# Four chained graph layers on one core: the node tiles of the two sum layers cut into steps between the pieces of the count products, with shorter bias matmuls and own features added by VectorE

## The chip, the cores and the metric

One Trainium2 chip; the kernel runs on one of its NeuronCores. The metric is the device time of one execution in microseconds, given as the median of three runs. The engines go by their names in the profile: PE (TensorE, matmuls; PEld its weight loads), DVE (VectorE), ACT (ScalarE), POOL (GpSimd), SP (SyncE, which only issues transfers here).

## The reference

Four graph layers run one after the other on 6250 nodes of 128 features and 106250 edges sorted by destination; each is followed by a residual addition and a layer norm.

```python
edge_index = jnp.stack([src, dst])
x = _layernorm(x + _L0_gnn_ref(x, edge_index, edge_type_64, ...))   # attention over incoming edges
x = _layernorm(x + _L1_gnn_ref(x, edge_index, W1a, b1a, W1b, b1b, W2a, b2a, W2b, b2b))
x = _layernorm(x + _L2_gnn_ref(x, weights, roots, biases, edge_index, edge_type_8))   # mean per relation, twice
x = _layernorm(x + _L3_gnn_ref(x, coeff, W, h_bias, loop_weight, src, dst, edge_type_8))

def _gin_conv(h, src, dst, n_nodes, Wa, ba, Wb, bb):      # in _L1_gnn_ref
    agg = jax.ops.segment_sum(h[src], dst, num_segments=n_nodes)
    z = h + agg
    z = jax.nn.relu(z @ Wa + ba)
    return z @ Wb + bb
h = jax.nn.relu(_gin_conv(x, src, dst, n, W1a, b1a, W1b, b1b))
out = _gin_conv(h, src, dst, n, W2a, b2a, W2b, b2b)
```

The two `_gin_conv` are the two sum layers. The relation layers need for each edge the number of edges with its destination and its relation (`cnt`); the kernel counts them during the first sum layer and looks them up during the second.

## The kernel before

The program has six passes over the edges: attention (`GAT`), the two sum layers (`GIN1`, `GIN2`, here **pass 2** and **pass 3**), two relation passes (`RGCN1`, `RGCN2`) and the last layer (`BASIS`). A pass goes through 26 **turns** of 32 chunks of 128 edges. POOL gathers the source rows of a chunk from a table in memory by an indirect transfer (`turn`, line 660; the transfer is line 669), PE multiplies them with a mask of 40 destinations wide (`wo`), and DVE adds the product to a window of `acc`, which holds the sums of all nodes, features on partitions.

In passes 2 and 3 only 16 chunks of a turn are gathered (`gathered`, line 934: two groups of eight chunks, k = 0 and 1). The other 16 go through the **count products**: the first pass has written for them, for each node tile, how often each source stands in each destination window (`links`), and `linked` (line 950) multiplies the features of all 49 tiles, kept in SBUF as three bf16 parts (`xs`), with these counts: 147 matmuls of 160 columns a turn, in six pieces, of which `load_links` (line 555, SP) keeps three loaded. In pass 2 `count` (line 965) counts relations per window into bank 5, and DVE adds them to `acc[0:8, 1]` (`add_counts`). In pass 3 `pick` (line 975) looks the counts up: SP loads the types of eight chunks (`load_types`, three copies at partitions 0, 32 and 64), DVE makes a mask of them (`split_types`, line 1434), PE picks four times a turn, DVE takes the result (`take_pick`, line 1440).

A **node tile** is 512 nodes whose last edge has been added. Tiles 0 to 10 follow one another every two turns (`C` = 2, after `LAG` = 3 turns more), then come tiles of 256 and 384 nodes. `edge_pass` (line 362) writes the order, the same on every engine: in the main loop turn, `node` of tile j, turn, `node_end` of tile j.

```python
for u in range(C):
    T = eng.snap(first + u)
    turn(T, eng.snap(off + T), False)
    for step in node[:1] if u == 0 else ():
        step(j, eng.snap(off + first + 1), eng.snap(first + 1))
for step in node[1:]:
    step(j, eng.snap(off + first + C), eng.snap(first + C))
```

Each engine runs its list in order. `node` on PE (line 1017) turns the own features into bank 2 (12 bf16 matmuls, line 1046), in pass 2 spreads the counts onto three partition sets (line 1052), multiplies with the first layer's weights (1055), and for each 128 nodes adds the bias as a float matmul of one row (1062), in pass 3 the old features through the identity (1064), and the second layer (1065). Between these DVE adds the own features (1611) and ACT applies bias and relu (769). In pass 2 DVE makes three bf16 parts of the counts (1615 to 1625); in pass 3 it normalises the rows (1633 to 1646). `node_end` clears the tile's sums (1663), makes the bf16 parts of the new features in pass 2 (1670, 1673), and in pass 3 transposes the normed rows (1103) and makes the table for the eight relations: for each 128 nodes two matmuls of 512 columns into banks 0 and 1 (1110, 1112), copied out by ACT (827) and DVE (1679). Banks 0 and 1 are also those of the gathered products, bank 3 that of the rows.

`STEPS` names what each engine counts off in a tile; `after(..., name)` waits for such a step. `taken` counts added groups of gathered products, `links_added` added link windows, `counts_added` added count windows.

## Time and profile before

| | us |
|---|---|
| median of 3 runs (6480.94 to 6487.7) | 6485.49 |
| the profiled execution, its own time | 6492.54 |
| its span, first to last instruction | 6490.8 |
| pass 1, to about | 1602 |
| pass 2, 1602 to 2313 | 711 |
| pass 3, 2313 to 3291 | 978 |
| relation passes, 3291 to 5420 | 2129 |
| last pass, 5420 to 6490 | 1070 |
| PE busy, of the span | 3850.2 (59%) |
| POOL busy, of the span | 4000.1 (62%) |
| DVE busy, of the span | 2344.7 (36%) |

The page gives busy time for each engine; a view of windows splits it by stage, with the clock granted to TensorE as a share of its full speed. The timeline shows instructions in order, neighbours of one line merged (x12 is twelve of them): start, length, engine, line, operation, written tile and read tiles, shapes, and in brackets how long the engine had been idle before and what ended that. Ends of matmuls are modelled, so neighbours overlap somewhat.

### The profile page before, as it was taken

To read this page: it belongs to the slowest core of one execution; us is meant where nothing else is said; L and a number is where in the kernel's file an instruction comes from. 1 tells how busy PE (TensorE), PEld (TensorE's weight loads), DVE (VectorE), ACT (ScalarE), POOL (GpSimd) and SP (SyncE) were. 2 spreads that over 40 slices of the span, in tenths; PEclk is the share of its full clock that TensorE was granted. 3 is DMA by queue.
4 is the path that set the end of the run, shared out by engine and by line. 5 is a ranking of instruction groups with operands and counts; after the bars stand their busy time and mean duration, and the time that the engine had idled before them with its cause. 6 is when DMAs were issued, how large, how long until landed. Compare 5 with 4: busy or idle time off the path is not lost. (4 is left out here: it accounts for less than half of the span.)

```text
span 6490.8 us, 76286 instructions
## 1 busy us (share of the span) xinstructions
PE 3850.2 (59%) x21855; PEld 2951.2 (45%) x21856; DVE 2344.7 (36%) x6655; ACT 525.9 (8%) x909; POOL 4000.1 (62%) x4168
## 2 busy tenths in 40 slices
PE   5666666666888867777744554453444443444444
PEld 4443434344777766665533333333333333333333
DVE  6766666665333344444421111121111112122222
ACT  2212122212000000000000000000000000000000
POOL 4555455553655544344357777767777776777776
PEclk8767667767877777777755555555555555555555
DMA  4222222222544444444422222222222221222221
GB/s 111 80 69 83 68 77 73 75 72 80 133 124 127 122 141 117 120 127 131 118 63 66 79 78 78 79 87 54 56 56 56 56 56 48 55 56 56 56 56 53
DMA packets 443479, 534.26 MB, mean 82 GB/s; under 512 B 132494, under 2 KB 357263, under 8 KB 443335
## 3 DMA queue, kind: packets, MB, share of 16 engines
q0 software_dynamic: 133920, 276.53, 16.1%
q1 hardware_dynamic: 230983, 133.99, 7.9%
q10 hardware_dynamic: 78432, 122.26, 5.3%
q14 instruction: 108, 0.88, 0.0%
q8 instruction: 36, 0.59, 0.0%
HBM read 409.35 MB, written 124.17 MB: 82 GB/s over the span
## 5 line engine op out<-in xcount | busy, mean ns | idle before, releaser
L669 POOL DMA_INDIRECT msgs<-table_rel,idx x1664 | 1583.8, 952 | 590.8 <-issue 590.5
L921 PE MATMUL bank<-wo,msgs 128*128 128x40 f32 x4992 | 1139.6, 413 | 1150.8 <-DMA msgs<-table_rel,idx 810.5
L921 PEld LDWEIGHTS bank<-wo,msgs 128*128 128x128 f32 x4992 | 1085.2, 327 | 1230.0 <-DMA msgs<-table_rel,idx 730.8
L669 POOL DMA_INDIRECT msgs<-table_gin,idx x832 | 796.7, 958 | 891.0 <-DMA idx<-src_i 565.9
L669 POOL DMA_INDIRECT msgs<-table,idx x832 | 821.2, 987 | 718.9 <-DMA idx<-src_i 421.9
L669 POOL DMA_INDIRECT msgs<-table_basis,idx x832 | 793.8, 954 | 271.5 <-issue 270.0
L919 PE MATMUL bank<-wo,msgs 128*128 128x80 f32 x1664 | 403.8, 429 | 552.5 <-DMA msgs<-table_basis,idx 383.5
L1362 DVE TENSOR_TENSOR acc<-acc,bank 128x40 f32 x624 | 122.8, 197 | 1490.9 <-PE bank L921 1449.1
L919 PEld LDWEIGHTS bank<-wo,msgs 128*128 128x128 f32 x1664 | 367.8, 329 | 589.2 <-DMA msgs<-table_basis,idx 353.1
L961 PE MATMUL bank<-msgs,xs 128*128 128x160 bf16 x5148 | 476.5, 263 | 48.9 <-DMA msgs<-links 24.0
L961 PEld LDWEIGHTS bank<-msgs,xs 128*128 128x128 bf16 x5148 | 450.7, 113 | 61.2 <-issue 35.0
L1336 DVE TENSOR_SCALAR late<-late 128x1000 bf16<-128x1000 f16 (+1 forms) x832 | 381.1, 492 | 200.5 <-PE bank L896 197.8
L895 PE MATMUL bank<-late 128*128 128x500 bf16 (+1 forms) x832 | 349.5, 420 | 141.2 <-ACT wo L729 90.0
L896 PE MATMUL bank<-late 128*128 128x500 bf16 (+1 forms) x832 | 345.3, 415 | 0.0
L1360 DVE TENSOR_TENSOR acc<-acc,bank 128x80 f32 x208 | 49.6, 239 | 714.6 <-PE bank L919 693.5
L895 PEld LDWEIGHTS bank<-late 128*128 128x128 bf16 x832 | 88.1, 106 | 365.7 <-DVE late L1336 280.6
L961 PE MATMUL bank<-link_third,xs 128*128 128x160 bf16 x2496 | 213.3, 248 | 63.0 <-DMA link_third<-links 63.0
L943 PE MATMUL bank<-wo,msgs 128*128 128x40 f32 x1664 | 218.0, 293 | 34.3 <-DMA msgs<-table_gin,idx 17.5
L961 PEld LDWEIGHTS bank<-link_third,xs 128*128 128x128 bf16 x2496 | 198.5, 106 | 67.4 <-issue 67.4
L943 PEld LDWEIGHTS bank<-wo,msgs 128*128 128x128 f32 x1664 | 210.9, 205 | 37.5 <-issue 18.8
L729 ACT ACTIVATE wo<-bank 128x500 bf16<-128x500 f32 x208 | 120.5, 579 | 910.7 <-PE bank L896 910.7
L905 PE MATMUL bank<-ident,gm 128*1 128x128 f32 x104 | 26.2, 346 | 229.5 <-DVE gm L1546 229.5
(230 smaller groups left out, 3977.0 us busy)
## 6 DMA issues: line engine op xcount, KB each, us to landing
msgs<-links SPq DMA_DIRECT2D x156, 320.0 KB
link_third<-links SPq DMA_DIRECT2D x104, 320.0 KB
msgs<-table_rel,idx POOLq DMA_INDIRECT x1664, 2.5
links<-wo ACTq DMA_DIRECT2D x104, 250.0 KB, 2.1
table_rel<-stage ACTq DMA_DIRECT2D x50, 512.0 KB, 3.0
links<-wo ACTq DMA_DIRECT2D x104, 240.0 KB
table_rel<-late ACTq DMA_DIRECT2D x48, 512.0 KB, 3.1
msgs<-links SPq DMA_DIRECT2D x52, 360.0 KB
```

The costliest lines, as they stand in the source:

```text
L669: pool.indirect_dma_start(out=msgs[k][:, c, 0:width], out_offset=None, in_=tables[p], in_offset=bass.IndirectOffsetOnAxis(ap=idx[k][:, c:c ...
L729: nc.scalar.activation(out_[:, 0:m], bank[left][:, 0:m], ACT.Copy).then_inc(cleared, 1)
L895: pe.matmul(bank[left][:, 0:m], low_hot[u % 2][:, c, :], hot[:, 0:m], **st)
L896: pe.matmul(bank[right][:, 0:width - m], low_hot[u % 2][:, c, :], hot[:, m:width], **st).then_inc(pos_used, 1)
L905: pe.matmul(bank[7][0:1, 0:P], gm[:, k:k + 1], ident[:], start=True, stop=True).then_inc(gmax_t, 1)
L919: m = pe.matmul(o.rearrange("p (a w) -> p a w", a=2), msgs[k][:, c, 0:D], wo[k][:, :, c, :], **st)
L921: m = pe.matmul(o[:, 0:W], msgs[k][:, c, 0:D], wo[k][:, 0, c, :], **st)
L943: m = pe.matmul(bank[k][:, q * W:(q + 1) * W], msgs[k][:, c, 0:D], wo[k][:, 0, c, :], start=c % QUAD == 0, stop=c % QUAD == QUAD - 1)
L961: m = pe.matmul(out_, xs[:, n, k, :], link_in[i % 3][:, :, (n - TP[i]) * W:(n - TP[i] + 1) * W], start=n + k == 0, stop=n == TILES - 1 and ...
L1336: vec.tensor_scalar(pos_ring[i % 3][:, 0:end - first], count_row[:, first:end], pos[:, at:at + 1], None, ALU.is_equal).then_inc(pos_ready, 1)
L1360: m = vec.tensor_tensor(acc[:, :, win], acc[:, :, win], o.rearrange("p (a w) -> p a w", a=2), ALU.add)
L1362: m = vec.tensor_tensor(acc[:, 0, win], acc[:, 0, win], o[:, 0:W], ALU.add)
```

## The change

The sum layers get an order of their own, `gin_pass`. A node tile's work no longer stands between turns but is handed into the turn that follows: `turn` calls `at(name, stage)` at fixed places, and there a step of `gin_steps` is run if this turn has a tile. The first of a pair of turns carries "node", the second "end". The last two tiles' ends, and all of the last tile, stay whole between or after turns. Further:

- pass 2's count matrix has two sets of the relations (partitions 0 and 32), so 40 rows instead of 8, and the counts are cut to two bf16 parts from `acc`, not three through a spreading matmul; count additions stand between the link additions (`add_linked`), and PE's `count` ahead of the second gathered group;
- the row biases are bf16 in three parts (`b_parts`), one matmul of three rows;
- in pass 3 DVE adds the old features (new step "sum"); two type loads instead of three; the wide tables go through banks 2 and 3 (in `RGCN1` too, where PE now waits for both ACT copies of a tile).

```diff
+        def gin_pass(eng, p, needed, off, turn, sweep, steps=None, ...):
+            def run(T, kind=None, tile_=None, first=False):
+                t = eng.snap(off + T)
+                def at(name, stage):
+                    if steps and name == kind:
+                        steps(kind, stage, tile_[0], t, T, *tile_[1:])
+                turn(T, t, first, at)
...
+            with eng.Fori(int(apart), LAG + 1) as T:
+                run(T)
+            with eng.Fori(0, FULL - 1) as j:
+                first = eng.snap(j * C + (LAG + 1))
+                for u in range(C):
+                    run(eng.snap(first + u), {0: "node", 1: "end"}.get(u), (j,))
+            after = (FULL - 1) * C + LAG + 1
+            run(after, "node", (FULL - 1,))
...
+            whole("end", FULL - 1, eng.snap(off + (NB - 1)), NB - 1)
+            run(NB - 1, "node", TAIL_TILES[0])
...
+            whole("end", TAIL_TILES[0][0], eng.snap(off + NB), NB, *TAIL_TILES[0][1:])
+            for kind in ("node", "end"):
+                whole(kind, TAIL_TILES[1][0], eng.snap(off + NB), NB, *TAIL_TILES[1][1:])
@@ PE @@
-                        m = pe.matmul(bank[5][0:NREL, q * W:(q + 1) * W], oe_b[:, c, :], hot_b[:, c, :],
+                        m = pe.matmul(bank[5][0:SETS, q * W:(q + 1) * W], oe_b[:, c, :], hot_b[:, c, :],
-                def gin_turn(T, r, _):
+                def gin_turn(T, r, _, at):
+                    at("node", 0)
                     if p == GIN1:
                         linked(T, (0, 1, 2))
+                        at("node", 1)
                         gathered(T, 0, r, landed_before)
-                        linked(T, (3, 4, 5))
+                        linked(T, (3,))
+                        at("node", 2)
+                        linked(T, (4, 5))
+                        count(u)
                         gathered(T, 1, r, landed_before)
-                        count(u)
                     if p == GIN2:
+                        at("end", 0)
                         linked(T, (0,))
+                        at("end", 1)
                         pick(T, 0, u)
-                        linked(T, (1, 2))
+                        linked(T, (1,))
+                        at("end", 2)
+                        linked(T, (2,))
+                        at("node", 1)
                         gathered(T, 0, r, landed_before)
                         pick(T, 1, u)
+                        at("end", 3)
                         linked(T, (3,))
+                        at("node", 2)
                         pick(T, 2, u)
+                        at("end", 4)
                         linked(T, (4, 5))
+                def wide_tables(i, k, *place):
+                    if k == 0:
+                        pe.wait_ge(a, pe.snap(i * KA + KA))
+                    if k < m:
...
+                    if k == m - 1:
+                        pe.wait_ge(s["lo_taken"], rows0 + m)
+                        pe.wait_ge(s["hi_taken"], rows0 + m)
@@ DVE @@
+                        if p == GIN1:
+                            if q == 0:
+                                dve.wait_ge(counted, u + 1)
+                            for h in range(2):
+                                add_count(h * GQ + q, fc[h][q], u)
-                def gin_turn(T, r, _):
+                def gin_turn(T, r, _, at):
+                    at("node", 0)
                     gather_hot(T, 0, r)
                     if p == GIN1:
+                        at("node", 1)
                         make_count_hot(T, u)
+                        at("end", 0)
                         add_gathered(0, T, 0, r, True)
+                        at("end", 1)
-                        add_linked(T, r)
+                        add_linked(T, r, u)
                         add_gathered(1, T, 0, r, True)
-                        add_counts(T, u)
                     if p == GIN2:
                         split_types(0, u)
                         vec.tensor_tensor(hot_b[:, 0:G, :], *hot_of(G, cols), ALU.is_equal)
+                        at("end", 0)
+                        at("end", 1)
                         take_pick(T, 0, u, wo[0][:, 0, 0:GH, :])
                         split_types(1, u)
+                        at("end", 2)
                         add_gathered(0, T, 0, r, True)
                         take_pick(T, 1, u, wo[1][:, 0, 0:GH, :])
                         split_types(2, u)
+                        at("end", 3)
+                        at("node", 1)
                         take_pick(T, 2, u, hot_b[:, 0:GH, :])
                         split_types(3, u)
+                        at("end", 4)
+                def gin_steps(kind, stage, i, t, done, *place):
...
+                        cut = part(3, n).bitcast(BF16)[:, 0:n]
+                        vec.tensor_copy(cut[0:SETS], acc[0:SETS, 1, cols]).then_inc(v, 1)
+                        vec.tensor_tensor(counts[32:32 + NREL, cols], acc[32:32 + NREL, 1, cols], cut[32:32 + NREL],
+                                          ALU.subtract).then_inc(v, 1)
+                        vec.tensor_copy(counts[0:NREL, cols], cut[0:NREL]).then_inc(v, 1)
...
+                        vec.tensor_tensor(source[:, 0:m, :], by_tile(3)[:, 0:m, :], source[:, 0:m, :], ALU.add).then_inc(v, 1)
+                        normed(i, m, va, aa, source, rows)
+                def take_wide(i, k, *place):
...
+                    vec.tensor_copy(stage[b][:, 512:1024], bank[3][:]).then_inc(s["hi_taken"], 1)
```

In the order of instructions, PE in pass 2's main loop, before, behind the 12 own-feature matmuls (`acc,spread` is the spreading of counts, `b_row,ones` the bias, `m_sb,work` a layer's weights with the tile, `msgs,xs` and `link_third,xs` pieces of the count products, `wo,msgs` gathered chunks):

```order
L1052 MATMUL bank<-acc,spread 72x512
L1031 REGISTER_ALU
L1055 MATMUL bank<-work,m_sb 128x512
L1062 MATMUL bank<-b_row,ones 128x128
L1065 MATMUL bank<-m_sb,work 128x128
...
L961 MATMUL bank<-msgs,xs 128x160 x48
L961 MATMUL bank<-link_third,xs 128x160 x24
```

With the change:

```order
L1013 MATMUL bank<-msgs,xs 128x160 x48
L1013 MATMUL bank<-link_third,xs 128x160 x24
L1087 REGISTER_ALU
L1099 MATMUL bank<-work,m_sb 128x512
L988 ISA
L989 ISA
L993 ISA
L995 MATMUL bank<-wo,msgs 128x40 x8
L1010 REGISTER_ALU
L1013 MATMUL bank<-msgs,xs 128x160 x27
L1103 MATMUL bank<-b_parts,ones_b 128x128
L1104 MATMUL bank<-m_sb,work 128x128
```

Three pieces now stand between the own features and the first layer, and a gathered group and a fourth piece between the first layer and the rows; the spreading is gone.

PE in pass 3's second turn of a pair, with the change (`ident,work` the transposes, `late,work` the wide tables, `acc,work` a pick):

```order
L1111 MATMUL bank<-ident,work 128x128 x4
L1007 ISA
L1010 ISA
L1013 MATMUL bank<-msgs,xs 128x160 x24
L1120 REGISTER_ALU
L1124 MATMUL bank<-late,work 128x512
L1126 MATMUL bank<-late,work 128x512
L360 ISA
L360 TENSOR_LOAD base_i
L1032 ISA
L1035 ISA
L1035 MATMUL bank<-acc,work 128x40 x4
```

Before, the transposes were followed by all eight wide matmuls; now the first pair stands behind the first link piece, the second behind the second, the third ahead of the fourth and the last ahead of the fifth.

DVE in pass 3's first turn of a pair, with the change, from the third split of types (1539) over the tile's rows to the third `take_pick` (1545):

```order
L1539 TENSOR_TENSOR work<-work,bank 40x1024
L1625 TENSOR_TENSOR work<-bank,work 128x512
L1662 BN_STATS stats<-work 128x6 x4
L1667 BN_AGGR mv<-stats 128x2 x4
L1670 RECIPROCAL rstd<-sd 128x4
L1675 TENSOR_SCALAR work<-work,mv,rstd 128x128 x4
L1545 TENSOR_TENSOR wo<-wo,bank 128x320
```

Before, the normalisation stood between two turns, with no split or pick waiting behind it; the addition (1625) is new on DVE.

## Rows read from the trace of the kernel before

**Rows 1.** Windows, passes 2 and 3: PE, PEld, DVE, ACT, POOL; clock, DMA share, GB/s
```profile
1602.00:2313.00 711.00, 587.77 (x5881) 516.56 (x5881) 229.63 (x654) 31.80 (x52) 400.90 (x416) 0.76 0.46 123
2313.00:3291.00 978.00, 736.50 (x6198) 590.28 (x6198) 412.66 (x940) 55.21 (x101) 395.77 (x416) 0.78 0.44 127
```

**Rows 2.** Timeline of TensorE (start us, us, instruction, [idle before <-releaser]): tiles 0, 10
```profile
1694.64 1.80 PE L1046 MATMUL bank<-ident_b,xs 128*128 128x128 bf16 x12 [4.56 <-DVE acc L1431]
2234.69 1.73 PE L1046 MATMUL bank<-ident_b,xs 128*128 128x128 bf16 x12 [4.67 <-DVE acc L1431]
2425.57 1.71 PE L1046 MATMUL bank<-ident_b,xs 128*128 128x128 bf16 x12 [1.62 <-DVE acc L1387]
3176.67 1.74 PE L1046 MATMUL bank<-ident_b,xs 128*128 128x128 bf16 x12 [1.13 <-DVE acc L1387]
```

**Rows 3.** Timeline of TensorE around one node tile of pass 2
```profile
1850.27 0.97 PE L971 MATMUL bank<-wo 128*8 128x40 bf16 x32
1855.91 1.73 PE L1046 MATMUL bank<-ident_b,xs 128*128 128x128 bf16 x12 [4.66 <-DVE acc L1431]
1859.47 2.08 PE L1055 MATMUL bank<-work,m_sb 128*128 128x512 f32 x2
1862.33 0.79 PE L1062 MATMUL bank<-b_row,ones 1*128 1x128 f32 x2 [0.78 <-ACT work L769]
...
1867.97 5.93 PE L961 MATMUL bank<-msgs,xs 128*128 128x160 bf16 x48
```

**Rows 4.** Timeline of TensorE, the two turns behind that tile
```profile
1875.40 1.92 PE L943 MATMUL bank<-wo,msgs 128*128 128x40 f32 x16
...
1885.98 3.49 PE L961 MATMUL bank<-msgs,xs 128*128 128x160 bf16 x48 [0.82 <-issue]
...
1893.75 3.63 PE L943 MATMUL bank<-wo,msgs 128*128 128x40 f32 x16 [2.61 <-DVE wo L1410]
```

**Rows 5.** Timeline, first turns of pass 2: TensorE, and gathers of GpSimd
```profile
1630.59 5.17 PE L961 MATMUL bank<-msgs,xs 128*128 128x160 bf16 x48
...
1686.99 1.93 PE L943 MATMUL bank<-wo,msgs 128*128 128x40 f32 x8 [3.62 <-DMA msgs<-table_gin,idx]
1688.85 1.23 PE L971 MATMUL bank<-wo 128*8 128x40 bf16 x32
...
1691.28 0.95 POOL L669 DMA_INDIRECT msgs<-table_gin,idx  x1 [0.31 <-issue]
```

**Rows 6.** Timeline of TensorE, node part and first turn of a tile, pass 3
```profile
2801.34 1.71 PE L1046 MATMUL bank<-ident_b,xs 128*128 128x128 bf16 x12 [1.17 <-DVE acc L1387]
...
2814.21 3.41 PE L961 MATMUL bank<-msgs,xs 128*128 128x160 bf16 x24
2820.51 0.45 PE L983 MATMUL bank<-acc,work 72*128 x8 [2.89 <-DVE work L1438]
...
2831.61 0.40 PE L983 MATMUL bank<-acc,work 72*128 x8 [1.32 <-DVE work L1438]
...
2836.11 1.82 PE L961 MATMUL bank<-link_third,xs 128*128 128x160 bf16 x24 [2.38 <-DMA link_third<-links]
```

**Rows 7.** The same, end part of the tile and next turn's start
```profile
2840.93 0.65 PE L1103 MATMUL bank<-ident,work 128*128 128x128 f32 x4 [1.05 <-issue]
...
2846.80 1.13 PE L1112 MATMUL bank<-late,work 128*128 128x512 f32 x2
...
2853.30 1.83 PE L961 MATMUL bank<-msgs,xs 128*128 128x160 bf16 x24 [1.57 <-DVE late L1679]
```

**Rows 8.** Timeline of VectorE, pass 3: type splits, normalised rows, wide copy
```profile
2390.70 1.22 DVE L1438 TENSOR_TENSOR work<-work,bank 72x1024 bf16<-72x1024 int32 x1
...
2395.08 1.22 DVE L1438 TENSOR_TENSOR work<-work,bank 72x1024 bf16<-72x1024 int32 x1 [1.27 <-DMA work<-et_flat]
...
2816.46 1.37 DVE L1646 TENSOR_SCALAR work<-bank,mv,rstd 128x128 f32<-128x128 f32 x4
...
2849.87 0.69 DVE L1679 COPY late<-bank 128x512 f32<-128x512 f32 x1 [1.22 <-PE bank L1112]
```

More of the change, by code:

```diff
@@ L63 @@
           ["flat", "std", "xhi", "xmid"], ["lin", "den", "rows"]),
-    GIN1: (["zin", "hi", "rest", "mid", "low", "midrows", "lowrows", "zero", "xrest", "xlow"],
-           ["hidden", "rows", "xhi", "xmid"], ["own", "counts", "lin", "rows"]),
-    GIN2: (["zin", "stats", "aggr", "rstd", "out", "zero"], ["hidden", "std", "store", "keep"],
+    GIN1: (["zin", "hi", "mid", "hirows", "zero", "xrest", "xlow"],
+           ["hidden", "rows", "xhi", "xmid"], ["own", "lin", "rows"]),
+    GIN2: (["zin", "sum", "stats", "aggr", "rstd", "out", "zero"], ["hidden", "std", "store", "keep"],
            ["own", "lin", "rows", "back"]),
@@ L422, in edge_pass @@
                 return
-            if apart:
-                turn(0, eng.snap(off + 0), True)
-            with eng.Fori(int(apart), LAG) as T:
+            with eng.Fori(0, LAG) as T:
                 turn(T, eng.snap(off + T), False)
@@ L547, in load_types @@
                         sp.wait_ge(types_hot, sp.snap(u * 4 + g))
-                        for first in (0, 32, 64):
+                        for first in (0, 32):
                             sp.dma_start(types[first:first + NREL, :],
@@ L630, in _, with steps @@
                     fetch(0, TURN // P)
-                node = {GAT: (next_rows, nothing, nothing), GIN2: (nothing, next_rows)}.get(p, ())
+                def steps(kind, stage, i, t, done, *place):
+                    if kind == "end" and stage == 0:
+                        next_rows(i, t, done, *place)
                 if p in GINS:
-                    edge_pass(sp, p, needed, off, gin_turn, node, sweep=gin_sweep, apart=True)
+                    gin_pass(sp, p, needed, off, gin_turn, gin_sweep, steps if p == GIN2 else None, apart=True)
                 else:
-                    edge_pass(sp, p, needed, off, turn, node)
+                    edge_pass(sp, p, needed, off, turn, (next_rows, nothing, nothing) if p == GAT else ())
             sp.wait_ge(S[BASIS]["rows_stored"], 16 * NT)
```

321 lines of the change are left out of this document (198 added, 123 removed).

## The prediction, made before the change was run

> **What bounds the kernel now.** I read the busy times by stage first [rows 1]. The change touches passes 2 and 3, the two sum layers. In neither is one engine full: TensorE (PE) is busy 83% and 75% of the time, GpSimd (POOL) 56% and 40%, VectorE (DVE) 32% and 42%. What costs is waiting between engines. The starts of the own-feature matmuls give the beat [rows 2]: ten node tiles take 540.05 us in pass 2 and 751.10 us in pass 3, so 54.0 and 75.1 us for a tile with its two turns.
>
> Then the timeline of PE around one tile of pass 2 [rows 3]. The count matmuls end at 1851.24, the next link matmul starts at 1867.97: 16.7 us, against 0.8 us between two turns with no tile between them [rows 4]. Of the 16.7, 4.66 is a wait for VectorE's eight count additions and 0.78 a wait for ScalarE; the rest is PE's own: 1.7 own features and 1.9 spreading up to 1859.47, 2.1 first layer, 5.6 for four pairs of bias and row matmuls (0.70 each). The stop costs again behind it: the 48 link matmuls after it take 5.93 us and the same 48 in the next turn 3.49. That is the lower and the upper of PE's two levels (1.2 and 2.4 GHz); the mean granted clock of the pass is 0.76 [rows 1]. The tile's second half, on DVE alone, makes `gather_hot` late in the next turn: PE idles 2.61 us and gathers at the low clock, 3.63 us for 1.92 [rows 4].
>
> **What would bound pass 2 next** is in its first turns, which have no tiles [rows 5]. POOL issues a gather every 1.25 us, 0.95 busy and 0.30 issue; 16 a turn are 20.1 us. PE waits 3.62 us for landed messages there, and three turns (1630.59 to 1690.08) take 59.5 us, 19.8 each. That floor does not move.
>
> In pass 3 a tile's two turns are cut by a node part (2800.18 to 2814.21, 14.0 us) and an end part (2839.88 to 2853.30, 13.4 us) [rows 6, 7]. The turn between takes 25.7 us and the one behind the end part what is left of the 75.1, 22.0. PE's work in each at the upper clock is 16.5: links 11.1 (147 at 1.82 for 24), two gathers of 1.92, four picks of 0.4. Inside, PE waits 2.89 for the first type split on DVE, 1.32 for the third, 2.38 for the last link load, which SyncE (SP) issues only after that split [rows 6]. From one split to the next through SP's type load is at least 4.4 us [rows 8].
>
> **The change, part by part.**
>
> Pass 2. The tile's steps move between link pieces, so the waits of 4.66 and 0.78 find PE with link matmuls in hand: zero for them while those last (the next step's operand is ready 2 to 3 us after the step before, the three pieces ahead of it take 5.3). If that cover failed they would come back, 5.4 a tile. The spreading matmul goes, 1.9. Four float bias matmuls (0.70 each at the low clock) become bf16 ones of three rows. No row has that shape; the nearest are 128-column bf16 matmuls, 12 in 1.73 us, 0.14 each [rows 3], and the upper bound is the 0.70 of now. I take 0.14, so 2.2 less. PE's tile work is then 1.7 + 2.1 + 4 x 0.70 + 0.6 = 7.2 us at the low clock, about 5 at the upper. A turn at the upper clock is 147 link matmuls at 1.82 for 24 (11.1), two gathers of 1.92 and 0.97 for the counts: 15.9 [rows 3, 4, 6]. Two turns, a tile and two gaps of 0.8 are 38 to 41 us of PE. POOL needs 2 x 20.1 = 40.2. **POOL becomes the bound.** Lower end 40.2; upper end 47.4, if each turn still waits the 3.6 us for messages on top; I take 42.5, near the lower end, as the tile-free turns ran at 19.8. Gain 54.0 - 42.5 = 11.5 a tile, for twelve tiles 138 us (the thirteenth has no turn to hide in). DVE drops three of six count conversions, writes the type matrix twice and adds 40 partitions for 8: with 230 of 711 us busy [rows 1] it takes that in, at no cost to PE. Queued behind its new wait for `counted` in `add_linked` are the second gathered add and the next turn's masks; eight count adds and four link adds interleaved are some 3.4 us, and the next link piece on PE waits for the last of them. PE has the count and the second gather to do meanwhile, 2.9 us, and a gap of 0.8: nothing to 0.5 us a turn, in the 42.5.
>
> Pass 3. The node part keeps 1.7 + 1.0 to 2.1 + 4 x (0.14 + 0.5) = 5.4 to 6.5 us on PE, say 6.2. Gone are the four own-feature float matmuls with the identity (DVE adds them, some 0.7 us, as its copy of 512 columns [rows 8]), the float biases, and waits of 1.17, 0.90 and 0.87. The end part keeps its transposes and eight wide matmuls at 1.0 to 1.1 [rows 7], 9.1 us. So PE's work for a pair is 2 x 16.5 + 6.2 + 9.1 = 48.3 us. Of the waits, the split wait of 2.89 stays in the node turn (own features and one piece cover about 2.9 of the 5 us from a turn's last pick to the first split). In the end turn a wide step fills it. The one before the third pick is filled in both. New waits: the normalisation now stands on DVE between the third split and the third `take_pick`: an add of 0.7, then the chain that now runs from the end of the row matmuls (2814.21) to 2817.83 [rows 6, 8], so some 4.5 us. The fourth split comes 7 us after the rows; PE has 5.9 us of link and gather work, so 1 us is lost, and the link additions start late, 1 us more. And in the end turn PE waits after the fourth wide step for a copy that stands behind the fourth split: 5.2 us after the third split, less 2.5 of PE's work, is 2 to 3 us. Waits come to some 6 us, and about 4 for stretches at the low clock after the longer ones: 58 us a pair, 17 less than 75.1. Bounds: 52 (waits of 4, clock up throughout) and 66 (today's turns of 25.7 and 22.0, each with its waits, plus 15.3 of steps and 3 of new waits). Ten tiles give 170 us; the eleventh and twelfth have only their node part in a turn, 14.0 - 6.2 = 8 each: 186 us.
>
> SP: two type loads stand for three behind each split; the own-row load is moved past the first index load, and what it waits for was done a turn before. POOL's queue does not change. In pass 3 an index load stays behind the third split on SP, so POOL starts late; but PE waits for no message in [rows 6], and my 29 us a turn leave POOL's 20.1 a slack of 9. The relation passes: the wide tables use other banks and wait for one ScalarE copy more in each tile. POOL sets their time, so nothing. On the way into pass 2 stand nine short DVE operations (256 columns, so each with its wait about the 0.7 of 512 columns in [rows 8] or less): between 0, under the wait for the first links, and 6 us; I take 3.
>
> On the clock: the trace has the upper level after long filled stretches and the lower after the stops [rows 3, 4], and the sum above assumes it mostly up. The Trainium skill (TensorE: Matmul & The Clock Gate, "A second HAM failure mode: psum-queue depth-cycling") says that short idles between groups of matmuls, often repeated, can make the clock swing; by it the change, which trades two long stops for many short ones, would gain less. It is the third rival.
>
> **Sum.** 138 + 186 - 3 = 321 us off the profiled execution's 6492.5 (span 6490.8): 6171. That execution is 7 us above the median of the three runs, 6485.5, so against the median **6165 us**.
>
> **The rivals.**
> 1. Hand-overs are not filled. All steps are in order on DVE and ScalarE; if every step finds its operand late, pass 3 stays at its upper end of 66 (gain 107) and pass 2 at about 45 (gain 108): 6485 - 212 = about 6273. For it: DVE is the releaser of most waits of PE in pass 3 [rows 6]. Against it: in four of five places the operand is made a whole piece earlier.
> 2. Better than forecast: clock up nearly throughout, pass 2 at POOL's 40.2, pass 3 at 52: 166 + 248 - 3, so 6075.
> 3. The other side: PE stays at the low clock. Where: pass 2 waits for POOL in each turn as in [rows 5], pass 3 at each hand-over. Price, from the low rows: 24 links 3.41, 16 gathered 3.63, count 1.23: a turn of pass 2 is 29 us, a pair with its tile 67, against 54.0; a pair of pass 3 is 2 x 29.5 + 7.6 + 16.5 = 83, against 75.1. That adds 10 x (13 + 8) and some 15 for the tails: about 6710. It decides from where the sum of both pairs passes today's 129.1: mine is 100.5 and the low one 150, so from 58% of PE's time at 1.2 GHz. For it: a wait of 2.61 was followed by low-clock gathers. Against it: turns with waits of 3.6 reached the upper level again within 5 us [rows 5], and 0.76 and 0.78 are the means with the long stops.
> 4. The change does not do what it says, because one in-order wait (the DVE one for the rows) merely carries the stop along: no difference.
>
> **Numbers.** My forecast 0.62, own range 6110 to 6230; rival 1 0.20; rival 2 0.10; rival 3 and other losses 0.06; rival 4 0.02. Some 0.2% is what a measurement of this kernel can tell from nothing. All but rivals 3 and 4 are faster: 0.92, 0.02, 0.06. The range reaches to rivals 1 and 2: 6080 to 6285.
>
> **What would show it.** Right: tile starts 42 to 43 us apart in pass 2 and about 58 in pass 3, POOL without long waits for indices in pass 2, PE waiting for landed messages there; no wait for count additions; wait for the fourth wide copy in the end turns. Wrong: PE waiting over 3 us at a hand-over, tile starts over 66 us apart in pass 3, or a granted clock in these passes under 0.7.

## The result, and the profile after

The changed kernel takes **6065.1 us** (median of four runs, 6063.1 to 6067.8) against 6485.8 (6480.9 to 6487.7) for the kernel before on the same chip: ratio 0.935, 95% interval 0.9338 to 0.9361. Forecast were 6165 us and a range of 6080 to 6285. The direction was right; the gain of some 420 us is 100 us larger than my sum of 321 and lies 15 us beyond the range, at rival 2 (6075).

The same two windows as in [rows 1], cut at the same events of the program, in the changed kernel (columns as there):

```profile
1600.00:2160.00 560.00, 493.13 (x5817) 465.28 (x5817) 220.19 (x669) 34.91 (x57) 397.69 (x416) 0.88 0.59 158
2160.00:2875.00 715.00, 603.12 (x6051) 499.70 (x6051) 411.63 (x954) 55.20 (x101) 393.86 (x416) 0.92 0.60 169
```

POOL's work is unchanged (397.69 for 400.90, 393.86 for 395.77 us busy); the time around it shrank, and PE's mean granted clock rose from 0.76 and 0.78 to 0.88 and 0.92. The beat, from the starts of the own-feature matmuls of tiles 0 and 10 of each pass (timeline of PE), to be laid beside [rows 2]:

```profile
1694.27 1.48 PE L1093 MATMUL bank<-ident_b,xs 128*128 128x128 bf16 x12
...
2098.27 0.95 PE L1093 MATMUL bank<-ident_b,xs 128*128 128x128 bf16 x7
...
2271.39 1.33 PE L1093 MATMUL bank<-ident_b,xs 128*128 128x128 bf16 x12
...
2787.16 0.84 PE L1093 MATMUL bank<-ident_b,xs 128*128 128x128 bf16 x12
```

(Where a row says x7, the window was cut inside it; the start counts.) Ten tiles take 404.0 us in pass 2 and 515.8 in pass 3: **40.4 us a pair of turns for 54.0, and 51.6 for 75.1.** None of the four starts has a wait ahead of it, where all four had one before.

The two profiled executions (spans 6490.8 and 6061.3, 429.5 apart) split so:

| stretch | before | after | difference |
|---|---|---|---|
| start to first gather of pass 2 | 1602.7 | 1610.1 | +7.5 |
| first gather to tile 0, pass 2 | 92.0 | 84.1 | -7.8 |
| tiles 0 to 10, pass 2 | 540.1 | 404.0 | -136.1 |
| tile 10 of pass 2 to tile 0 of pass 3 | 190.9 | 173.1 | -17.8 |
| tiles 0 to 10, pass 3 | 751.1 | 515.8 | -235.3 |
| tile 10 of pass 3 to the first relation gather | 116.6 | 90.6 | -26.0 |
| relation passes and last pass, to the end | 3197.5 | 3183.5 | -14.0 |

The timeline of PE over the turn of pass 2 that carries a tile's steps, against [rows 3]:

```profile
1774.73 1.50 PE L1093 MATMUL bank<-ident_b,xs 128*128 128x128 bf16 x12
1776.17 4.40 PE L1013 MATMUL bank<-msgs,xs 128*128 128x160 bf16 x48
1780.40 1.82 PE L1013 MATMUL bank<-link_third,xs 128*128 128x160 bf16 x24
1782.06 1.06 PE L1099 MATMUL bank<-work,m_sb 128*128 128x512 f32 x2
1782.96 1.87 PE L995 MATMUL bank<-wo,msgs 128*128 128x40 f32 x16
1784.67 2.04 PE L1013 MATMUL bank<-msgs,xs 128*128 128x160 bf16 x27
1786.64 0.22 PE L1103 MATMUL bank<-b_parts,ones_b 3*128 3x128 bf16 x1
1786.79 0.49 PE L1104 MATMUL bank<-m_sb,work 128*128 128x128 f32 x2
1787.21 0.23 PE L1103 MATMUL bank<-b_parts,ones_b 3*128 3x128 bf16 x1
...
1796.43 3.49 PE L1013 MATMUL bank<-msgs,xs 128*128 128x160 bf16 x48 [1.28 <-DVE acc L1494]
...
1803.60 1.08 PE L995 MATMUL bank<-wo,msgs 128*128 128x40 f32 x8 [1.15 <-DMA msgs<-table_gin,idx]
```

No step has a wait ahead of it; the three pieces between the own features and the first layer last 5.9 us and cover the operand's way through DVE. The first layer takes 1.06 us for 2.08, and a bias with its row matmul 0.57 us (1786.64 to 1787.21) for 1.44 in the kernel before; in both, the upper clock level stands here against the lower one there. What is left is a wait for the link additions, now interleaved with the count additions, and one for landed messages. POOL, in the same stretch, issues a gather every 1.25 us (waits of GpSimd over tiles 0 to 10 of pass 2):

```profile
POOL msgs L719 <- issue: 94.8, 311, 0.3
POOL msgs L719 <- PE bank L995: 1.8, 6, 0.3
POOL msgs L719 <- DMA idx<-src_i: 1.2, 4, 0.3
```

It waits 3.0 us in 404 for anything but its own issue: pass 2 runs at POOL's pace. In pass 3 the timeline of PE shows these waits in one pair, and, from 2482.62 on, consecutive rows whose starts will matter below:

```profile
2478.15 3.30 PE L1013 MATMUL bank<-msgs,xs 128*128 128x160 bf16 x24
2482.29 0.40 PE L1035 MATMUL bank<-acc,work 40*128 x8 [0.84 <-DVE work L1539]
2482.62 1.83 PE L1013 MATMUL bank<-msgs,xs 128*128 128x160 bf16 x24
2484.29 1.82 PE L1013 MATMUL bank<-link_third,xs 128*128 128x160 bf16 x24
2485.95 1.06 PE L1099 MATMUL bank<-work,m_sb 128*128 128x512 f32 x2
2486.85 1.87 PE L995 MATMUL bank<-wo,msgs 128*128 128x40 f32 x16
2488.66 0.37 PE L1035 MATMUL bank<-acc,work 40*128 x8
...
2496.27 1.82 PE L1013 MATMUL bank<-link_third,xs 128*128 128x160 bf16 x24 [0.91 <-DMA link_third<-links]
...
2501.69 3.38 PE L1013 MATMUL bank<-msgs,xs 128*128 128x160 bf16 x24 [0.86 <-DMA msgs<-links]
...
2522.64 1.82 PE L1013 MATMUL bank<-msgs,xs 128*128 128x160 bf16 x24 [1.97 <-issue]
```

The waits here add to 4.6 us (and 51.3 over ten pairs, so 5.1 a pair), where [rows 6, 7] had 2.89, 1.32, 2.38, 1.57 and more in one pair. The last of them stands behind the fourth wide step, where PE waits for DVE's copy, which stands behind the fourth split of types: it was forecast, at 2 to 3 us.

### The profile page after: what moved, and what is told of

Same layout as the page of the kernel before. It is cut to its first block and busy times, and to the rows that moved or that the text cites. A ratio compares the mean times of both kernels' runs of the same rounds, so it can differ in the third digit from the quotient of the medians.

```text
span 6061.3 us, 75279 instructions
## 1 busy us (share of the span) xinstructions
PE 3634.8 (60%) x21633; PEld 2813.0 (46%) x21634; DVE 2325.6 (38%) x6660; ACT 525.9 (9%) x909; POOL 3974.8 (66%) x4168
## 5 line engine op out<-in xcount | busy, mean ns | idle before, releaser
L1013 PE MATMUL bank<-msgs,xs 128*128 128x160 bf16 x5148 | 459.2, 257 | 66.8 <-DMA msgs<-links 34.7
L1013 PEld LDWEIGHTS bank<-msgs,xs 128*128 128x128 bf16 x5148 | 429.9, 110 | 89.4 <-issue 48.8
L1013 PE MATMUL bank<-link_third,xs 128*128 128x160 bf16 x2496 | 191.0, 233 | 20.9 <-DMA link_third<-links 20.9
L1013 PEld LDWEIGHTS bank<-link_third,xs 128*128 128x128 bf16 x2496 | 176.8, 98 | 29.4 <-issue 29.4
```

The source lines that it names most:

```text
L1013: m = pe.matmul(out_, xs[:, n, k, :], link_in[i % 3][:, :, (n - TP[i]) * W:(n - TP[i] + 1) * W], start=n + k == 0, stop=n == TILES - 1 and ...
```

## The experiments

Ratios are against the kernel before on the same chip and in the same hours; the beat is the mean of ten pairs of turns, from the starts of the own-feature matmuls in the profiled execution.

| run | median us | ratio (95%) | pass 2, us a pair | pass 3, us a pair |
|---|---|---|---|---|
| before | 6485.8 | 1 | 54.0 | 75.1 |
| changed | 6065.1 | 0.935 (0.9338 to 0.9361) | 40.4 | 51.6 |
| e1_whole | 6313.9 | 0.9724 (0.9709 to 0.9739) | 45.9 | 68.3 |
| e2_bias_float | 6087.0 | 0.9375 (0.9361 to 0.9389) | 40.4 | 52.7 |
| e3_own_on_pe | 6086.2 | 0.9374 (0.9361 to 0.9387) | 40.5 | 53.2 |
| e4_copy_first | 6074.4 | 0.9352 (0.934 to 0.9365) | 40.5 | 51.2 |
| e5_link_first | 6056.2 | 0.933 (0.9317 to 0.9343) | 40.3 | 51.6 |
| e6_pick_later | 6033.5 | 0.9295 (0.9283 to 0.9308) | 40.3 | 49.7 |
| e7_fewer_gathers | 6021.1 | 0.9277 (0.9262 to 0.9291) | 37.4 | 51.3 |
| e8_filler_before | 6489.0 | 0.9998 (0.9988 to 1.0008) | 54.1 | 75.1 |
| e9_own_rows_later | 6011.4 | 0.9271 (0.9256 to 0.9286) | 40.4 | 47.6 |
| e10_own_rows_only | 6064.2 | 0.9343 (0.933 to 0.9356) | 40.4 | 51.5 |
| e11_filler_66 | 6454.7 | 0.9949 (0.9936 to 0.9963) | 50.5 | 75.1 |
| e12_two_moves | 6030.3 | 0.9292 (0.9278 to 0.9305) | 40.4 | 48.6 |

Medians of different batches of runs differ by the chip's hour (the kernel before stood at 6496 in the batch of e1 to e4), so neighbours are compared by their ratios: 0.001 is 6.5 us. The beat repeats better: pass 3 of the kernel before, which e8 and e11 leave as it is, is 75.1 in all three executions, and pass 2 is 40.3 to 40.5 in the nine runs whose pass 2 should be POOL's.

**e1: cover or work?** In every engine's order the steps go back whole between the turns:

```diff
-            with eng.Fori(0, FULL - 1) as j:
-                first = eng.snap(j * C + (LAG + 1))
-                for u in range(C):
-                    run(eng.snap(first + u), {0: "node", 1: "end"}.get(u), (j,))
+            with eng.Fori(0, FULL) as j:
+                first = eng.snap(j * C + LAG)
+                run(first)
+                whole("node", j, eng.snap(off + first + 1), eng.snap(first + 1))
+                run(eng.snap(first + 1))
+                whole("end", j, eng.snap(off + first + 2), eng.snap(first + 2))
```

> The changed kernel with every step of a node tile run whole between two turns, in the places where the kernel before had them; the short bias matmuls, the addition of own features on DVE and the direct type counts stay. Theory A (the gain comes from cover: POOL, DVE and PE no longer stop for each other): most of the gain is lost. Pass 2 goes from 40.4 us a pair of turns to about 49 (54.0 less 1.9 of spreading, 2.2 of biases and 1 of clock), pass 3 from 51.6 to about 69 (75.1 less some 6 for four float own-feature matmuls, four float biases and their clock), so 12 x 8.6 + 11 x 17.4 = some 290 us more: about 6355 us. Theory B (the gain comes from the work that was taken away): about 6100 us, pass 2 at most 43 and pass 3 at most 54 us a pair. Granted clock: by A back at 0.76 to 0.80 in both passes, by B at 0.88 or more.

Measured: 45.9 and 68.3 us a pair, clock 0.80 and 0.83. Of the 13.6 us that a pair of pass 2 lost, 8.1 go without any interleaving, and 5.5 need it; in pass 3 6.8 and 16.7. In all some 180 us are the removed work and 240 the cover (ratios 1, 0.9724, 0.935). So A holds in the main, but I had put the removed work of pass 2 at 5.1 and it is 8.1. Of the 6.8 in pass 3, e2 and e3 below account for 2.7; the other parts (two type loads for three, other banks, less of the lower clock) were not run apart. The timeline of PE around a whole tile of e1:

```profile
1879.93 0.84 PE L1090 MATMUL bank<-ident_b,xs 128*128 128x128 bf16 x12
1884.36 2.08 PE L1096 MATMUL bank<-work,m_sb 128*128 128x512 f32 x2 [3.58 <-DVE work L1608]
1887.21 0.28 PE L1100 MATMUL bank<-b_parts,ones_b 3*128 3x128 bf16 x1 [0.78 <-ACT work L818]
...
1890.83 5.78 PE L1010 MATMUL bank<-msgs,xs 128*128 128x160 bf16 x48
...
1909.41 5.03 PE L1010 MATMUL bank<-msgs,xs 128*128 128x160 bf16 x48 [1.39 <-DVE acc L1491]
```

From the start of the own features, which now follow the turn's last matmul without a wait, to the next link matmul it is 10.9 us, where the whole stop was 16.7 in [rows 3]: the wait for count additions has moved behind the own features (3.58 there, where 4.66 stood ahead of 1.8 of own features), spreading is gone, and a bias takes 0.21 of PE where it took 0.72, both at the lower level. The wait of 2.61 for `gather_hot` with its slow gathers [rows 4] is gone too, but little of that is DVE's doing: its masks start 2.7 us behind its clearing of the sums for 3.4 before. PE, counted from that same clearing, comes to them 2.6 us later than before, after a wait of 1.39 for the interleaved additions and 48 links of 5.03 us. The clock behind the stop stayed low: 5.78 for 48 links.

**e2 and e3: which engine bounds which pass?** Each puts work back on PE. e2:

```diff
-pe.matmul(rows[:, k, :], ones_b[:], brow("b1b" if p == GIN1 else "b2b"), start=True, stop=False)
+pe.matmul(rows[:, k, :], ones[0:1, :], b_row[0:1, ROW_BIAS.index("b1b" if p == GIN1 else "b2b"), :], start=True, stop=False)
```

> The changed kernel with the float bias matmuls of one row in place of the bf16 ones of three rows, for both sum layers. Theory A (pass 2 is bound by POOL's gathers, pass 3 by PE): pass 2 stays at 40.4 us a pair (within 0.3), pass 3 takes four times 0.3 to 0.4 us more for a pair, 1.2 to 1.7, so 13 to 20 us in all: 6078 to 6085 us. Theory B (PE bounds pass 2 as well): both passes take 1.2 to 1.7 us a pair more, 28 to 40 us in all: 6093 to 6105 us.

Measured: 40.4 (unchanged) and 52.7, +1.1: theory A. The ratio is up 0.0025, 16 us. In pass 2 the longer biases cost nothing, since PE waits for POOL's messages anyway (15.4 us in its ten pairs). e3:

```diff
+pe.matmul(rows[:, k, :], ident[:], part(4, n)[:, k * P:(k + 1) * P], start=False, stop=False)
...
-vec.tensor_tensor(source[:, 0:m, :], by_tile(3)[:, 0:m, :], source[:, 0:m, :], ALU.add).then_inc(v, 1)
-after(v, va, 0, "sum")
```

> The changed kernel with pass 3's own features added by PE again (four float matmuls with the identity) and DVE's addition left out. Theory A (PE bounds pass 3, DVE's node part is covered): PE gets some 4 x 0.4 to 0.8 = 1.6 to 3.2 us a pair more, and DVE's normalisation starts 0.7 us earlier, which nothing waits for: pass 3 at 53 to 55 us a pair, 18 to 35 us more in all, 6083 to 6100 us. Theory B (DVE's chain in the node turn sets the beat of pass 3): the pair gets 0 to 0.7 us shorter, 6057 to 6065 us.

Measured: 53.2, +1.6, ratio up 0.0024 or 16 us: A, at its lower end and a little under it in the sum (four float matmuls of 128 columns are 1.7 us at 0.42 each, start to start, 1786.79 to 1787.21). Theory B is out: DVE's addition of 0.7 us costs pass 3 nothing.

**e7: what is next behind POOL in pass 2.** Two of a turn's 16 gathers are left out in both sum layers, and PE's waits for landed messages count accordingly:

```diff
 for c in range(n_q * QUAD):
+    if p in GINS and c == n_q * QUAD - 1:
+        continue
     pool.indirect_dma_start(
```

> The changed kernel with 14 of the 16 gathers of a turn in both sum layers: the last rows of each half are left out, PE multiplies what stands there. POOL needs 14 x 1.25 = 17.5 us a turn for 20.1. Theory A (POOL's issue of gathers bounds pass 2, PE is next): pass 2 falls from 40.4 us a pair to what PE needs, 36 to 38 us, pass 3 stays at 51.6 within 0.4: 35 to 50 us less in all, some 6020 us. Theory B (pass 2 is held by PE, the landing of DMAs or the link loads): pass 2 stays at 40 or above, 0 to 10 us less in all.

Measured: 37.4 us a pair in pass 2, pass 3 at 51.3, 44 us less in all (6021.1). A holds. With 14 gathers POOL would be done in 35.0; PE needs 37.4, with its waits for link additions (16.7 us in ten tiles) inside. So POOL sets 40.2 and PE stands 3 us behind it: that is the slack out of which e2's longer biases were paid without a trace in the time. The window of e7 from tile 0 to tile 10 of pass 2 (columns as in [rows 1]) shows PE busy 353.60 of 373.59 us:

```profile
1689.49:2063.08 373.59, 353.60 (x4483) 334.30 (x4482) 162.17 (x490) 25.45 (x40) 267.40 (x281) 0.95 0.66 175
```

**e8 and e11: what does the clock cost in the kernel before?** PE's wait ahead of each tile of pass 2 is filled with matmuls into a bank that nobody reads, 40 of them in e8 and 66 in e11:

```diff
+if p == GIN1:
+    pe.wait_ge(v, va)
+    for k in range(FILL):
+        pe.matmul(bank[6][:, 0:160], ident_b[:], xs[:, k % 49, :, :].rearrange("p k c -> p (k c)")[:, 0:160], start=True, stop=True)
```

> The kernel before, with 40 matmuls of 160 columns on PE (into a bank that nobody reads) at the head of each tile of pass 2, where PE waits 4.66 us for the additions of counts; the output is unchanged. They last 2.8 us at the upper clock and 5.6 at the lower. Theory A (what the stop costs behind it is the clock: 48 links in 5.93 us for 3.49, and the tile's steps at the lower level): with the wait filled the clock holds, and each of 13 tiles is 3 to 5 us shorter: 40 to 65 us less than the kernel before, ratio 0.990 to 0.994. Theory B (the waits alone cost, or the clock falls in the remaining short stops all the same): ratio 0.999 to 1.003.

> The kernel before with 66 filler matmuls in place of 40, some 4.85 us at the upper clock, so that no wait is left ahead of a tile of pass 2 (with 40 of them 1.71 us were left, the granted clock fell all the same and nothing was gained). Theory A (the wait ahead of the tile, down to 1.7 us, brings the clock down): own features take 0.84 us for 1.7, the first layer 1.06 for 2.0, the 48 links behind the tile 3.49 for 5.9 to 6.1: 5 to 7 us less a tile, less 0.2, so 60 to 85 us less than the kernel before, ratio 0.987 to 0.991. Theory B (the short waits inside the tile, 0.78 for ScalarE, or the small float matmuls bring it down by themselves): links behind the tile still at some 6 us, ratio 0.999 to 1.003.

e8 gained nothing (0.9998, pair 54.1). A wait of 1.71 us was left, and behind it first layer and links ran at the lower level:

```profile
1857.59 1.68 PE L1052 MATMUL bank<-ident_b,xs 128*128 128x128 bf16 x12 [1.71 <-DVE acc L1437]
...
1860.20 1.95 PE L1061 MATMUL bank<-work,m_sb 128*128 128x512 f32 x2
...
1868.59 6.11 PE L962 MATMUL bank<-msgs,xs 128*128 128x160 bf16 x48
```

Its mean granted clock from tile 0 to 10 is 0.82 against 0.77, yet no time was gained: the fillers themselves ran at the upper level, and a mean over a stretch counts them too. e11 gained 33 us (0.9949, interval 0.9936 to 0.9963), about half of the lower end of what A said. Its timeline of PE:

```profile
1843.00 4.74 PE L1024 MATMUL bank<-xs,ident_b 128*128 128x160 bf16 x66
1847.64 1.65 PE L1052 MATMUL bank<-ident_b,xs 128*128 128x128 bf16 x12
...
1850.22 1.13 PE L1061 MATMUL bank<-work,m_sb 128*128 128x512 f32 x2
1852.13 0.48 PE L1068 MATMUL bank<-b_row,ones 1*128 1x128 f32 x2 [0.78 <-ACT work L770]
...
1855.36 3.48 PE L962 MATMUL bank<-msgs,xs 128*128 128x160 bf16 x48
...
1870.92 5.08 PE L962 MATMUL bank<-msgs,xs 128*128 128x160 bf16 x48 [0.82 <-issue]
...
1878.68 1.97 PE L944 MATMUL bank<-wo,msgs 128*128 128x40 f32 x16 [1.02 <-DVE wo L1416]
1880.48 5.34 PE L962 MATMUL bank<-msgs,xs 128*128 128x160 bf16 x51
```

With no wait ahead of the tile its steps and the 48 links behind it run at the upper level, as A said (first layer 1.13 for 2.08, links 3.48 for 5.93). Only the own features still take 1.65 us where A had 0.84; why is open. The next turn, however, which ran its first links in 3.49 before [rows 4], now takes 5.08 for them and 5.34 for the 51 behind the first gathered matmuls. The low stretch has moved by a turn, and of some 7 us a pair that the tile won, 3.5 were left. So the stop ahead of the tile did bring the clock down behind it; that part of the mechanism is shown. What else decides where the low stretches fall is not.

**e4, e5, e6, e9, e10, e12: the waits that are left in pass 3.** Four small moves, tried alone and together:

```diff
 take_pick(T, 2, u, hot_b[:, 0:GH, :])                 # DVE: (1) the copy ahead of the split
-split_types(3, u)
 at("end", 4)
+split_types(3, u)
...
-load_links(T, (4,))                                   # SP: (2) piece 5 ahead of the types
+load_links(T, (4, 5))
 load_types(T, 3, u)
-load_links(T, (5,))
...
-pick(T, 0, u)                                         # PE: (3) the first pick one piece later
 linked(T, (1,))
+pick(T, 0, u)
...
-at("end", 0)                                          # SP: (4) own rows behind the first links
 load_links(T, (0, 1))
+at("end", 0)
```

e4 is (1) alone:

> The changed kernel with DVE's fourth wide copy taken ahead of the fourth split of types in pass 3. In the trace of the changed kernel PE waits 1.97 us in each end turn behind the fourth wide step. Theory A (that wait stands for the split ahead of the copy): it goes, 1 to 2 us of each of 11 pairs, the split being some 1 us later than now and the pick behind it covered: 6043 to 6055 us, end turns with no wait over 1 us there. Theory B (the wait moves on to the pick behind the split, and the pair is as long as before): 6062 to 6068 us.

e5 is (1) and (2):

> The copy ahead of the split as in e4_copy_first and, on SP, the load of link piece 5 ahead of the fourth load of types in pass 3. In the trace of e4_copy_first PE waits 0.82 us for the landed piece 5 of a turn and 0.87 us for the first piece of the next, 20 times together in ten tiles 9.9 and 10.7 us. Theory A (those waits stand for SP's order): the first goes, 0.8 to 1.2 us a pair, and the second shrinks as SP comes to the next turn earlier: pass 3 at 49.5 to 50.5 us a pair for 51.15, ratio to the kernel before lower by 0.0015 to 0.0030. Theory B (PE then meets the fourth split or pick that much earlier and waits there): pair unchanged within 0.3 us, ratio as e4_copy_first's (0.9352).

e6 is (1), (2) and (3):

> As e5_link_first, and on PE the first pick of a turn of pass 3 stands behind the second link piece in place of before it. In the trace of e4_copy_first PE waits 2.26 us in a node turn ahead of that pick for the first split of types. Theory A (PE's own waits are the loss): the piece of 1.67 us fills the wait, 1.3 to 1.7 us less a pair than e5_link_first. Theory B (DVE's chain of pick, next split, next pick sets the turn): the later pick makes the second split later and PE waits ahead of the second pick in its place; pair unchanged within 0.4 us, or up to 1.7 longer in the end turn.

e9 is all four:

> As e6_pick_later, and on SP the load of the next tile's own rows in pass 3 stands behind the first two link loads of the end turn in place of ahead of them. In the trace of e6_pick_later SP waits up to 3.8 us there for the normalised rows of DVE, once in each of ten pairs (35.5 us), and PE waits 1.00 us for the link piece behind it, with that piece at the low clock (3.38 us for 1.67). Theory A (that wait of SP makes the piece late): PE's wait goes, the pair is 1 to 3 us shorter, 11 to 33 us in all, ratio 0.9245 to 0.928. Theory B (the piece is late for its buffer or for the index load ahead of it): pair unchanged within 0.3 us.

e10 is (4) alone:

> The changed kernel with that move of SP's own-row load alone (no change of the copy, of the link load or of the pick). Theory A: PE's wait of 0.8 to 0.9 us for the first link piece of an end turn goes, pass 3 at 49.5 to 50.7 us a pair for 51.6, ratio 0.931 to 0.934. Theory B (DVE's order sets the pair, PE then waits for a split): within 0.3 us of 51.6, ratio 0.935.

e12 is (3) and (4):

> The changed kernel with two moves of the four of e9_own_rows_later: PE's first pick behind the second link piece, and SP's own-row load behind the first two link loads of the end turn; DVE's copy and SP's load of piece 5 stay as changed. Theory A (the waits are coupled: each of the four alone, or with one other, only passes the wait on to the next hand-over): at most half of e9's 4.0 us a pair, pass 3 at 49.5 us a pair or more, ratio 0.931 to 0.934. Theory B (these two removed the long waits by themselves, and the other two did nothing, as e4 and e5 suggest): 47.7 to 48.5 us a pair, ratio 0.927 to 0.929.

Measured: (1) shortens the wait behind the fourth wide step from 1.97 to 0.83 us, and the pair by 0.4: of its two theories B was nearer, since the waits for splits, now later, rise from 15.3 to 19.1 us in ten pairs. (2) removes the wait for `link_third` wholly (9.9 us in ten pairs), and the pair is no shorter (51.6 for e4's 51.2); DVE's split takes it over, 26.8 us for 19.1: theory B. (3) takes 1.9 us off, more than A's 1.3 to 1.7. (4) alone removes the wait for the first link piece (10.8 us in ten pairs) and gains nothing, as B said; the waits of PE over its ten pairs are

```profile
PE bank L1035 <- DVE work L1539: 31.8, 20, 2.4
PE bank L1013 <- issue: 17.6, 10, 2.0
PE bank L1013 <- DMA link_third<-links: 9.2, 10, 1.2
```

where in the changed kernel the first of these lines reads 15.3 in ten waits and the second 15.8: DVE's splits take more than the whole over. The pair is no longer for that, as the granted clock rose from 0.94 to 0.97 at the same time. The same move on top of (1), (2) and (3) is worth 2.0 us a pair, theory A of e9. In e12 (3) and (4) give 3.0 of the 4.0 us of all four, more than A's half and 0.1 us outside B's range: neither theory as written. The longest waits went by these two, and what (1) and (2) add to them is 1.0 us, though the two had given nothing by themselves. e9's waits of PE in pass 3, tiles 0 to 10:

```profile
PE bank L1034 <- DVE work L1538: 11.9, 12, 1.1
PE bank L1012 <- issue: 8.3, 10, 0.8
PE bank L1034 <- issue: 2.5, 9, 0.4
PE bank L1125 <- DVE stage L1656: 2.4, 9, 0.3
...
```

25.5 us for 51.3 in the changed kernel. e9, at 6011 us (0.9271), is faster than the changed kernel (0.935), with intervals that lie apart.

## Why the prediction was right or wrong

**What bounds pass 2: right; the size was taken too high.** POOL is the bound (its waits above, e2, e7), at 40.4 us a pair, 0.2 above the 40.2 that I gave as the lower end. I took 42.5, in the thought that some wait for messages would be left on top. In e7 PE needs 37.4, so PE's small waits (27 us in ten pairs of the changed kernel) fit into the slack. What was mis-sized is the choice inside the bounds: my own sum for PE, 38 to 41 us, made me leave room above POOL's 40.2; with PE's real need 3 us below it the pair ran at the floor itself. Over ten tiles that is 21 us of the miss.

**The cover of pass 2's steps: right.** No step waits, and e1 shows what cover is worth there: 5.5 us a pair. The new wait for the interleaved additions came, at 13.7 us in ten pairs, 1.4 a pair, where I had nothing to 0.5 a turn; it lies inside POOL's slack.

**PE's work in pass 3: the step that failed.** The forecast was 48.3 us of work, 6 of waits and 4 of low clock, 58.3 a pair; measured are 51.6. Read from start to start in the pair above, the work is 43.0, and with waits of 5.1 there remain 3.5 for the stretches at the lower level and breaks too short to be listed (under 0.15 us). I had added the durations of rows, and in the trace a row of merged matmuls reaches past the start of the next, its end being modelled: 24 links are 1.82 us long but start 1.67 apart (2482.62, 2484.29), 16 gathered ones 1.87 and 1.81, a pick 0.37 and 0.30, the first layer 1.06 and 0.90, four biases with their row matmuls 2.30 in all, a pair of wide matmuls 1.8 to 1.9 where I had 2.1. Start to start a turn is 5 x 1.66 + 1.97 of links, 2 x 1.81 and 4 x 0.30, 15.1 for my 16.5; the node part 1.5 + 0.9 + 2.3 = 4.7 for 6.2; the end part 0.7 + 4 x 1.85 = 8.1 for 9.1. That is 5.3 of the 6.7 us, 53 of the 65 us in ten tiles. Some 4.2 of the 5.3 are the overlap of rows; the other 1.1 is in the node part, whose 6.2 stood near the upper end of my own 5.4 to 6.5, with the first layer as slow as at the lower level. e12 bounds the work from another side: its pass 3 has a mean granted clock of 0.99 from tile 0 to tile 10, and its 48.6 us a pair less 3.8 of waits leave 44.8 for all that PE does, below my 48.3 in any case. In pass 2 the same error was hidden by POOL.

**The waits of pass 3: the sum near, its parts not.** I had 2.9 us for the first split, 1 ahead of the fourth, 1 for late link additions and 2 to 3 for the fourth wide copy, some 6. Over ten pairs the changed kernel has

```profile
PE bank L1013 <- issue: 15.8, 10, 2.0
PE bank L1035 <- DVE work L1539: 15.3, 10, 2.3
PE bank L1013 <- DMA msgs<-links: 10.8, 10, 1.6
PE bank L1013 <- DMA link_third<-links: 8.9, 10, 1.1
...
```

that is 1.6 a pair behind the fourth wide step, for the copy, 1.5 for the first split and nothing for the fourth split or the additions, but 2.0 for two link loads that my list did not have. That the sum came within 1 us of mine is in part luck.

**The bias of three rows**, which no row had shown: taken as 0.14, and 0.15 to 0.16 start to start at the upper level (1786.64 to 1786.79). e2 gives 1.1 us a pair in pass 3 for the four, at the upper level; the 2.2 that I took in pass 2 were for the lower one (0.21 for 0.72 in e1), and POOL's floor hides them. **Own features on DVE**: right, e3 gives 1.6 us a pair for the way back. **The tails**: tile 10 of pass 3 to the end of the pass gave 26 us where I had 16; from tile 10 of pass 2 to tile 0 of pass 3 it was 17.8 for the 23 of two more tiles. **The way into pass 2**: taken at +3, and nothing of it shows. From the last gather of pass 1 to the first of pass 2 it is 57.8 us before and 57.4 after, and from there to the first tile 7.8 us were gained.

**The whole miss**, 108 us between the two profiled executions (429.5 for 321): 21 in ten tiles of pass 2, 65 in ten tiles of pass 3, 10 in the tail of pass 3, 3 on the way into pass 2 and 14 in the relation and last passes, less 5 between the two sum layers. The 14 are no effect of the change: e8, whose relation passes are those of the kernel before, took 3183.9 us from the first relation gather to its end, as the changed kernel did (3183.5).

**SP: wrong, and hidden by luck of the sum.** I wrote that what the own-row load waits for "was done a turn before". It waits for the normalised rows, which the change itself moved into the turn right ahead: SP stands there 30.1 us in ten pairs (up to 3.0), with the two first link loads queued behind it, and PE's wait of 0.86 with the slow piece of 3.38 comes from it. e9 shows it: with the load behind the links that wait is gone, and the pair is 2.0 us shorter than in e6. e10 shows why it did not stand out: alone it is worth nothing.

**The rivals.** Rival 1 (unfilled hand-overs, 0.20) is out: the beats are far under 66 and 45. Rival 2 (0.10) comes nearest, by half of its mechanism: pass 2 stands at POOL's floor. Pass 3 is at 51.6 for its 52 by luck: that 52 was my work of 48.3 with waits of 4 and the clock up throughout, and what ran was work of 43.0, waits of 5.1 and a clock that was not up throughout. With the better reading of rows my own terms (43.0, 6 and 4) would have given 53. Rival 4 (the stop carried along, no difference) is out by 420 us. Rival 3 is out: the granted clock from tile 0 to tile 10 is 0.90 in pass 2 and 0.94 in pass 3, in a kernel that makes PE wait twice a pair in the one and four times in the other. One reason that I gave against it was read too freely, though: [rows 5] show gathers and counts at the lower level behind the wait of 3.62, and none of them shows the upper level again behind it. The Trainium skill (TensorE: Matmul & The Clock Gate, "A second HAM failure mode: psum-queue depth-cycling") has repeated short idles between groups of matmuls make the clock swing; by it the change would have gained less. The trace agrees that it swings (1.82 and 3.38 us for 24 links within one pair), and not that this outweighs the trade: the lower level costs at most 3.5 us a pair in pass 3, less than the 4 in my sum.

**The range** ended at 6080, short even of the 6075 that I had for rival 2. Its lower end was built from the same sums of durations as the forecast, so it could not cover an error that went in one direction in all of them.

## What to carry to other kernels

Price a chain of matmuls by the distance between starts of consecutive rows at the clock level in question, not by the sum of their durations: here the difference was some 4 of 48 us a pair, and most of what pass 3 was missed by. When one engine's floor stands some per cent above what the next engine needs with its own waits (40.2 against 37.4 here), take the floor itself. And when steps are interleaved, ask of each queue's wait what is behind it *in the new order* (a load whose condition used to be long met may now be the youngest one); then move several such waits together: here two of four moves gave nothing by themselves (e10 and the second in e5) and passed their time on to the next hand-over.

## What the runs showed of the hardware that was not expected

- A wait of the same length is followed by different levels: after 0.84 us the 24 links ran in 1.83 us (2482.62), after 0.86 us in 3.38 (2501.69), and after 1.97 us in 1.82 (2522.64). Behind the wait of 1.71 us in e8 and that of 3.58 in e1 the rows above show the lower level. The length of the wait just ahead does not tell the level. A filled stop (e11) moved the low stretch to the next turn and gave back half of what it had won.
- The first sum layer begins 6 to 11 us later in every kernel made from the changed one (first gather at 1609.8 to 1613.7) than in those made from the kernel before (1602.7 to 1604.0). The difference is there before the attention pass ends, a pass whose steps the change leaves as they were: its last gather starts at 1552.7 to 1556.0 against 1544.9 to 1546.6, and the way from there to the sum layer is 57.4 to 57.9 us in all of them. Why stays open.
- The mean duration of a relation gather differs between executions of like code, 947 to 952 ns in both families of kernels, and with it the time from the first relation gather to the end, 3182 to 3198 us. The 14.0 us in the last line of the table above are this difference.
